# Macaron block on one core: two up products moved, last down projection in two banks

## The edit

The first two products of `up(1, 0)` are issued after steps S5 and S9 of the last exponent quad, the second of them into bank 1 instead of 4. The last sequence's down projection puts its token tiles 0 and 1 in bank 1 and tiles 2 and 3 in bank 0; its residual and its store are made in halves, and the loop of stores is written out.

```diff
         def h_bank(g, i):
+            if g == B and i == 1:
+                return PS[:, 1, :]
             return PS[:, (4, 5, 6, 4)[i], :] if g == B - 1 else h_ps[:, i, :]
...
-            over_batches(sp, store)
-            sp.wait_ge(stored, 16 * B)
+            for b in range(B - 1):
+                store(b)
+            for n in range(2):
+                sp.wait_ge(ffn_res, 2 * B + n)
+                sp.dma_start(ov[B - 1][:, n * NT // 2:(n + 1) * NT // 2, :],
+                             x_sb[:, (B - 1) * NT + n * NT // 2:(B - 1) * NT + (n + 1) * NT // 2, :]).then_inc(stored, 16)
+            sp.wait_ge(stored, 16 * (B + 1))
...
                 if f == 1 and b == 0:
-                    pe.wait_ge(exp_done, E_CHUNKS * NQ)
+                    if parts[0] == 0:
+                        pe.wait_ge(p_evac, B - 1)
+                    else:
+                        pe.wait_ge(exp_done, E_CHUNKS * NQ)
...
                     for t in range(NT):
-                        last = pe.matmul(bank[:, t * P:(t + 1) * P], hT[:, g % 2, i, t * P:(t + 1) * P],
-                                         w2e[:, g % 2, i * P:(i + 1) * P], start=(f == 1 and i == 0 and t == 0),
-                                         stop=(i == HB - 1 and t == NT - 1))
+                        split = g == 2 * B - 1 and t >= NT // 2
+                        dst = PS[:, 0, :] if split else bank
+                        last = pe.matmul(dst[:, t * P:(t + 1) * P], hT[:, g % 2, i, t * P:(t + 1) * P],
+                                         w2e[:, g % 2, i * P:(i + 1) * P],
+                                         start=(f == 1 and i == 0 and t in ((0, 2) if g == 2 * B - 1 else (0,))),
+                                         stop=(i == HB - 1 and t in ((1, 3) if g == 2 * B - 1 else (3,))))
+                        if g == 2 * B - 1 and i == HB - 1 and t == NT // 2 - 1:
+                            last.then_inc(last_half, 1)
...
-            attention(B, [1])
+            attention(B, [1], {(1, "S5"): lambda: up(1, 0, (0,)), (1, "S9"): lambda: up(1, 0, (1,))})
...
-            up(1, 0)
+            up(1, 0, (2, 3))
...
+            def residual_half(n):
+                rows = slice((B - 1) * NT + n * NT // 2, (B - 1) * NT + (n + 1) * NT // 2)
+                if n == 0:
+                    dve.wait_ge(last_half, 1)
+                    dve.wait_ge(b2_added, B)
+                else:
+                    dve.wait_ge(ffn2_done, 2 * B)
+                dve.scalar_tensor_tensor(out=x_sb[:, rows, :].rearrange("p i c -> p (i c)"),
+                                         in0=(o_ps[1][1], PS[:, 0, :])[n][:, n * 2 * P:(n + 1) * 2 * P], scalar=0.5,
+                                         in1=x2_sb[:, rows, :].rearrange("p i c -> p (i c)"),
+                                         op0=ALU.mult, op1=ALU.add).then_inc(ffn_res, 1)
             for b in range(B):
+                if b == B - 1:
+                    residual_half(0)
+                    residual_half(1)
+                    break
                 residual(1, b, x2_sb, x_sb)
```

More of the change, by code:

```diff
@@ L192, in macaron_program @@
         ffn2_done = sem("ffn2_done")
+        last_half = sem("last_half")
         ffn_res = sem("ffn_res")
```

## The computation

```python
def ffn(x):                      # x: layer-normalised, (4, 512, 128)
    lt = x[:, 1:17]; even = lt[:, ::2]; odd = lt[:, 1::2]
    m1 = (even[:, :4, :, None] * odd[:, :4, None, :]).reshape(4, 512, 128)
    m2 = (even[:, 4:, :, None] * odd[:, 4:, None, :]).reshape(4, 128, 512)
    h = gelu(x @ W1.T + scale * einsum('bsd,bhd->bsh', x, m1) + b1)      # exact gelu
    return h @ W2.T + scale * einsum('bsh,boh->bso', h, m2) + b2
x = x + 0.5 * ffn(layernorm(x))
x = x + causal_attention(layernorm(x), 16 heads) @ w_proj + b_proj
x = x + 0.5 * ffn(layernorm(x))
```

## Where the time went without the edit

| what | value |
|---|---|
| time, median of 3 runs | 228.0 us (226.54 to 230.39) |
| the profiled execution, its own time | 225.99 us |
| its span in the profile | 224.2 us |
| TensorE busy | 201.4 us, 90% of the span |
| VectorE, ScalarE, GpSimd busy | 187.7, 146.6, 110.2 us |
| granted TensorE clock, mean | 0.992 of full |
| chain that ended last, TensorE | 62% |
| store of one sequence, 256 KB, issue to landing | 2.3 us, median of 4 |

### Profiler output for the unedited kernel

How to read it: one execution, slowest core, us unless ns; L and a number is a source line. 1 busy time by engine, 2 the same in 40 slices (tenths; PEclk the granted TensorE clock), 3 DMA queues, 4 the chain that set the end, 5 groups by cost and what they waited for, 6 DMA issues and landing times.

```text
span 224.2 us, 5938 instructions
## 1 busy us (share of the span) xinstructions
PE 201.4 (90%) x1753; PEld 105.9 (47%) x1753; DVE 187.7 (84%) x770; ACT 146.6 (65%) x264; POOL 110.2 (49%) x217
## 2 busy tenths in 40 slices
PE   4799999899977798999989899899899899999993
PEld 1478667537424233423333343334333345489763
DVE  4589969979997999999999989999989957838611
ACT  2233654441569898888979879789789896931440
POOL 3436301074296776687537547635657768303000
PEclk9889999999999999999999999999999999999999
DMA  6602237648026223372102202210200040033311
GB/s 185 178 1 107 86 94 261 181 122 280 3 85 205 71 72 110 110 213 74 53 24 75 74 5 71 74 49 25 71 1 2 3 174 18 1 98 89 99 50 47
DMA packets 20899, 19.86 MB, mean 89 GB/s; under 512 B 2062, under 2 KB 19852, under 8 KB 20876
## 3 DMA queue, kind: packets, MB, share of 16 engines
q1 hardware_dynamic: 20048, 19.04, 27.5%
q10 hardware_dynamic: 828, 0.53, 0.8%
HBM read 12.00 MB, written 7.37 MB: 86 GB/s over the span
## 4 chain that ended last, share of the span: by engine, by line
PE 62%; DVE 12%; issue 9%; ACT 6%; POOL 4%; DMA 3%; ACTq 1%; DVEq 1%; SPq 0%; POOLq 0%
PE PS L1038 12%; PE PS L929 11%; PE PS L907 11%; PE PS L980 8%; DVE nmax L1315 4%; PE PS L1004 4%; DVE PS L1315 4%; DMA scale_bc<-in_L_ffn_scale 3%; PE PS L895 2%; PE PS L1022 2%; PE PS L1065 2%; PE PS L1048 2%; PE PS L943 2%; PE PS L877 1%; ACT yT_raw L788 1%
## 5 line engine op out<-in xcount | busy, mean ns | idle before, releaser
L1315 DVE CUSTOM_DVE_ANT_0 PS<-PS,causal 128x512 f32<-128x512 f32 (+3 forms) x256 | 116.1, 544 | 5.7 <-PE PS L980 5.6
L749 ACT ACTIVATE PT<-PS 128x512 f32<-128x512 f32 x160 | 86.5, 593 | 8.0 <-PE PS L1004 6.4
L980 PE MATMUL PS<-kb,qb 48*128 48x512 bf16 (+3 forms) x256 | 51.6, 300 | 3.7 <-DVE nmax L1315 1.6
L619 POOL TENSOR_SCALAR_AFFINE_SELECT PT<-PT 128x512 f32<-128x512 f32 x64 | 39.2, 636 | 30.7 <-ACT PT L749 30.4
L1038 PE MATMUL PS<-PT,v_st 128*32 128x256 f32 (+2 forms) x640 | 50.3, 390 | 2.9 <-ACT yT_raw L788 2.2
L1004 PE MATMUL PS<-qb,kb 51*128 51x128 bf16 (+3 forms) x256 | 50.8, 300 | 1.0 <-DMA qb<-nmaxT 0.8
L1315 DVE DVE_READ_ACCUMULATOR2_ANT nmax<- 128x1 f32 x256 | 40.7, 159 | 0.0
L980 PEld LDWEIGHTS PS<-kb,qb 48*128 48x128 bf16 x256 | 17.7, 94 | 38.7 <-DVE nmax L1315 21.5
L929 PEld LDWEIGHTS PS<-w2e,hT 128*128 128x128 f32 x256 | 30.2, 192 | 2.2 <-issue 2.1
L929 PE MATMUL PS<-w2e,hT 128*128 128x128 f32 x256 | 31.2, 276 | 0.0
L532 POOL TENSOR_TENSOR rstd<-var_eps,mhalf 128x4 f32<-128x4 f32 x12 | 12.3, 1025 | 35.7 <-DVE var_eps L1196 32.0
(11 more groups left out here) (104 smaller groups left out, 207.8 us busy)
## 6 DMA issues: line engine op xcount, KB each, us to landing
even_bc<-even_rows SPq DMA_DIRECT2D x7, 512.0 KB, 3.8
qb<-q_rows SPq DMA_DIRECT2D x32, 96.0 KB, 2.3
kb<-k_rows SPq DMA_DIRECT2D x32, 96.0 KB, 2.3
q_rows<-qp SPq DMA_DIRECT2D x4, 384.0 KB, 2.6
k_rows<-kp SPq DMA_DIRECT2D x4, 384.0 KB, 2.7
x_sb<-in_L_attn_x SPq DMA_DIRECT2D x4, 256.0 KB, 5.5
q_rows<-qp SPq DMA_DIRECT2D x4, 256.0 KB, 3.0
k_rows<-kp SPq DMA_DIRECT2D x4, 256.0 KB, 3.0
```

What stands on the lines that cost most here:

```text
L619: pool.affine_select(out=part, in_=part, compare_op=ALU.is_ge, fill=0.0, base=0, pattern=[[0, 4], [1, P]], channel_multiplier=-1).then_inc ...
L749: act.activation(PT[:, j % 2, c * 512:(c + 1) * 512], e_bank(j, c), ACT.Exp).then_inc(exp_done, 1)
L980: return pe.matmul(dst, rows_of(qb, hh, j, ROWS)[:, i * P:w], rows_of(kb, hh, j, ROWS)[:, 0:w])
L1315: return dve.tensor_tensor_reduce(out=src, in0=src, in1=causal[:, T - src.shape[1]:T], scale=-1.0, scalar=-NEG, op0=ALU.add, op1=ALU.min, ...
```

## Measured

Slower: a run takes 0.69% more time than it did.

| | before | after |
|---|---|---|
| median of 20 runs | 225.89 us | 227.44 us |
| lowest of 20 runs | 224.28 us | 225.87 us |
| ratio after to before | | 1.0069, 95% interval 1.0044 to 1.0094 |
| the profiled execution, its own time | 225.99 us | 226.11 us |
| its span | 224.2 us | 224.4 us |

A forecast was written before the change was run, and what follows sets the result against it. The prediction took TensorE to bound the kernel where the change acts. A projection 0.5 us later, less 0.35 us for the residual and 0.1 for the store, summed to about 0: 228.1 us, range 226.3 to 229.8.

The forecast's parts named there:

- What bounds the stretch: From 176 us to the last residual: TensorE bounds almost every piece without waiting, so moving products among the exponentials wins nothing.
- The value products should end 1.8 us later: Value products behind the two moved products: end near 190.9 us instead of 189.11, the remaining two products near 192.7.
- What an inserted product costs: Two of four products in the 3.63 us piece move among the exponentials: 1.8 us moved, nothing won.
- ScalarE's later copy, table load and Gelus: Behind the last value product: next batch's first product waits 0.3 to 0.4 us, projection about 0.5 us later.
- The way to the slower side: Inserted products starve exponentials and Gelus: all 1.8 us added, bank wait doubled, 230.5 us; over 2% slower: chance 0.04.
- The tail: Last residual and store in halves: about 0.35 us gained behind the last product, about 0.1 us of the store's 2.3.
- The sum: Whole kernel: projection +0.5, residual -0.35, store -0.1 us, about 0 in all, so 228.1 us.

## Looking back

### Why the prediction was right in its range and wrong in its sum

The main cause of the slowdown is that the second product put forward still waits for all 160 exponentials. TensorE stood idle for 1.12 us before it, and with that wait alone taken away the kernel took 0.5 us more than before (from 0.3 less to 1.3 more) instead of 1.6; in the traces 1.1 us were won, with nothing lost behind it. That wait is the largest part of the 2.44 us by which the last projection came later. The others are dearer products, a gap before the first of them, and a wait for ScalarE, given below.

- **What bounds the stretch.** The prediction said that TensorE works there without a gap, so that products moved among the exponentials win nothing. Right. With one product put forward and no wait for the exponentials, the front still lost 0.3 us; with two and the wait taken away, the last projection still started 1.4 us late (16.24 us behind the exponent products that stand before the first inserted product, against 14.88).
- **"The value products should end 1.8 us later".** This is the step that failed; they ended 3.5 us later. It took the inserted products as pure work and did not read which branch of the changed condition each call takes. The 1.7 us too many are 1.12 us of the wait, 2 x 0.19 us because an inserted product takes 1.10 us where one in the row of four took 3.63 / 4 = 0.91, and 0.19 us before the first inserted product, until VectorE had its weights ready (with one product put forward that gap was 0.07 us). The wait could have been read from the trace before. There the last four exponentials end at 184.82 + 2.06 = 186.88 us, and TensorE reaches the place of the second product at the start of this piece:

```profile
185.87 1.86 PE PS L1038 x32
```

  The last exponential is 1.01 us later than that, and with the 0.10 us from its end to the start of the product it is 1.1 us. The first inserted product shifts both: it made the last exponential 1.29 us later and TensorE's arrival 1.28.
- **What an inserted product costs.** The prediction had its price as 0.91 us in either place, net zero. Each one taken out of the old row shortened it by 0.86 us (3.63 to 2.77 for one, to 1.91 for two) and took 1.10 in the new place, 0.24 more. On the dearer product, the Trainium skill, "TensorEngine Tiling (Array Packing)", Key Properties, says: "Changing tiling mode (not just tile) drains the TensorE". An inserted product uses the whole array (128 rows, 128 columns), and its neighbours use 51 rows or 32 columns, so there is one change more for each insertion if these shapes run in modes of their own. That would fit, but another cause fits as well: the next batch's row also took 0.24 us more (3.69 instead of 3.45) in the three kernels where TensorE had stood idle just before it, and there the work ahead of the idle time used the whole array too. The one inserted product with no idle time before it took 1.06 us. No run here separates the two.
- **ScalarE's later copy, table load and Gelus.** The prediction had 0.3 to 0.4 us of wait for the next batch's first bank, and the projection 0.5 us later in all. The wait was 0.41 us, close, and its mechanism was right: from the end of the value products to the first product of the next batch it took 2.76 us by way of ScalarE, and 2.77 with the exponentials' wait taken away. TensorE had 1.91 + 0.44 us of own work in that time. With three products left there it had 3.21 us, and did not wait. What was mis-sized is the delay in front, 1.8 us where the prediction had zero, and the row of products behind the wait, 3.69 us instead of 3.45. With the 0.41 that makes the projection 2.4 us later, not 0.5. The table load took 1.28 us. The Trainium skill, "ScalarE: Activation LUTs", What ACT_TABLE_LOAD costs, gives 1.283 us for the load, which the trace confirms, and a drain of 1.38 us beside it, which it does not show: copy (to 191.79 us), load (191.81 to 193.09) and Gelu (from 193.10) follow each other within 0.02 us, and the measurement decides.
- **The way to the slower side.** The prediction named starved exponentials, and a doubled wait for the next batch's banks, for 230.5 us. The exponentials were held up (ScalarE idled 1.46 us before the last four instead of 0.18), but with the wait for all of them taken away no value product waited, and the wait for the bank did not grow beyond 0.41 us. The loss came by another way.
- **The tail.** 0.35 us were forecast for the residual and 0.1, without a working, for the store. It was 0.27 and 0.49. The halves took 0.42 us each, more than half of 0.69. The store was undersized: in halves its issue to landing fell from 2.3 to 1.9 us. With only the tail changed, the span went from 224.2 to 223.4 us.
- **The sum.** Forecast +0.5 - 0.35 - 0.1, about 0. By the traces it was +2.44 - 0.27 - 0.49 = +1.7, by the runs +1.6 (interval 1.0 to 2.1). That the median of 227.44 us lies in the range of 226.3 to 229.8 is luck and says nothing for the sum. The range is 3.5 us wide, twice the effect, and it stands around 228.0 us, the median of the first three runs of before; over 20 runs that kernel has 225.89.

### What to carry to other kernels

Before work is put forward in an engine's queue, ask whether the engine idles there, and read every wait that the moved instruction takes along, branch by branch: one left over from the old place costs all that it waits. An "issue" piece in a chain of waits is to be held against the last thing that each of the instruction's semaphores counts, here the end of the last exponential, 0.1 us before the product started. How long such a wait will be can be read before the change is made: the time at which the awaited work ends, less the time at which the engine reaches the new place. Where two profiled executions start differently, lay them on each other at an instruction ahead of the change before comparing anything behind it.

### What the runs showed of the hardware

- The same full-array product took 1.06 to 1.10 us between products of 51 rows or 32 columns, in each of the four kernels that had one there; one fewer in a row of its kind made the row 0.86 us shorter.
- A row of four such products behind full-array transposes took 3.45 us where TensorE came to it without a pause (three kernels) and 3.69 us where it had stood idle for 0.41 us (three kernels).
- The last store in two parts of 128 KB, behind residual halves that ended 0.44 us apart, left 2.36 us between the last residual and the end of the span; the one of 256 KB left 2.85.
- The exponent products used above to lay the traces on each other started later where the granted clock had fallen ahead of them. They stood at 181.5 and 181.6 us in the two executions with a mean granted clock of 1.000, at 181.8 with 0.998, and at 183.0 in the three with 0.992. In the one of before, the granted clock was 1.00 over the first 5 us, 0.99 over the next 5, 0.67 from 10 to 15 us, a mix of the levels of 1.2 and 2.4 GHz, and 1.00 from 15 us on. Ahead of the fall TensorE had been busy for 5.44 of the first 10 us. In the kernel with only the tail changed it fell in the same place (0.71 from 10 to 15 us). In the one with one product put forward it stayed at 1.00 there and fell to 0.66 from 75 to 80 us, after 15 us in which TensorE had been busy for 10.66. The early and the late place lie 1.5 us apart, as much as the whole effect measured here. The mean clock does not sort the runs by itself: before had, at 1.000, spans from 222.4 to 222.9 us and from 224.0 to 224.3 us, and no kept trace shows what parts these.
